# Logit pieces kept out of every third pair on GpSimd, and one small negation moved from GpSimd to ACT

**Profiler page.** The page is one execution under the profiler, slowest core; times in us unless marked ns, Lnnn a source line. Parts: engine busy times, 40 slices in busy tenths (PEclk is TensorE's granted clock), DMA queues, the critical chain, the costliest instruction groups (busy, mean ns, idle before and its releaser), DMA issues.

```text
span 1149.7 us, 26362 instructions
## 1 busy us (share of the span) xinstructions
PE 966.0 (84%) x7780; PEld 710.4 (62%) x7781; DVE 961.1 (84%) x2102; ACT 776.7 (68%) x2055; POOL 725.1 (63%) x1204
## 2 busy tenths in 40 slices
PE   7999999999999999999857642122779999999994
PEld 6988888888888888888523221112645555555552
DVE  4999999999999999999777777888867777777773
ACT  3569998898888988889774355514655555555552
POOL 6777778687786877868349960000056666676664
PEclk9999999999999999999887775566879999999998
DMA  5547767677777767767484100000045555455541
GB/s 172 161 133 238 254 226 252 227 256 243 233 243 237 257 228 248 240 225 253 161 320 145 71 1 0 0 0 0 5 139 169 166 169 165 158 173 171 167 148 42
DMA packets 59325, 192.45 MB, mean 167 GB/s; under 512 B 10462, under 2 KB 10462, under 8 KB 59232
## 3 DMA queue, kind: packets, MB, share of 16 engines
q1 hardware_dynamic: 42912, 143.30, 37.3%
q0 software_dynamic: 16320, 47.98, 13.0%
HBM read 103.43 MB, written 93.32 MB: 171 GB/s over the span
## 4 chain that ended last, share of the span: by engine, by line
PE 44%; POOL 19%; DVE 16%; issue 14%; ACT 4%; POOLq 1%; DMA 1%; SPq 0%; DVEq 0%; ACTq 0%
PE bank L1412 6%; PE q_banks L1426 4%; PE q_banks L1427 4%; PE q_banks L1428 4%; PE bank L1450 3%; POOL big L630 3%; POOL y L471 3%; PE q_banks L1450 3%; POOL qT L595 2%; POOL qT L586 2%; PE bank L1623 2%; DVE y_pair L953 2%; PE q_banks L1645 2%; PE q_banks L1646 2%; PE q_banks L1647 2%
## 5 line engine op out<-in xcount | busy, mean ns | idle before, releaser
L1426 PE MATMUL q_banks<-w_hi,y_pair 128*128 128x200 f16 x1024 | 257.5, 251 | 5.2 <-DVE g_lo L977 4.0
L1428 PE MATMUL q_banks<-w_hi,y_pair 128*128 128x200 f16 x1024 | 257.5, 251 | 0.0
L1427 PE MATMUL q_banks<-w_lo,y_pair 128*128 128x200 f16 x1024 | 257.5, 251 | 0.0
L630 POOL DMA_INDIRECT big<-out_dram,idx_g x104 | 106.9, 1028 | 174.1 <-ACT idx_g L864 141.1
L686 ACT ACTIVATE y_pair<-bank 128x512 f16<-128x512 f32 x256 | 152.9, 597 | 65.8 <-PE bank L1412 62.5
L953 DVE TENSOR_TENSOR y_pair<-bank,y_pair 128x512 f16<-128x512 f32 x256 | 175.1, 684 | 25.8 <-ACT y_pair L686 25.0
L693 ACT ACTIVATE squares<-big,mvx 128x512 f16<-128x512 f32 x256 | 183.6, 723 | 13.2 <-DVE big L964 13.0
L1412 PE MATMUL bank<-ident,y 128*128 128x128 f32 x1024 | 156.1, 276 | 6.0 <-POOL y L471 5.5
L1412 PEld LDWEIGHTS bank<-ident,y 128*128 128x128 f32 x1024 | 124.5, 141 | 56.5 <-POOL y L471 15.3
L943 DVE BATCH_NORM_STATS2 stats<-big 128x6 f32<-128x512 f32 x220 | 150.1, 683 | 0.0
L621 POOL DMA_INDIRECT out_dram<-big,idx_s x100 | 102.3, 1023 | 71.7 <-issue 69.6
(11 more groups left out here) (300 smaller groups left out, 2580.7 us busy)
## 6 DMA issues: line engine op xcount, KB each, us to landing
big<-in_L_attn_x_dram SPq DMA_DIRECT2D x128, 512.0 KB, 4.4
out_dram<-big SPq DMA_DIRECT2D x128, 512.0 KB, 2.9
big<-in_L_ffn_experts_dram SPq DMA_DIRECT2D x8, 1024.0 KB, 5.3
big<-out_dram,idx_g POOLq DMA_INDIRECT x104, 3.4
out_dram<-big,idx_s POOLq DMA_INDIRECT x100, 2.8
big<-in_L_attn_wo_dram SPq DMA_DIRECT2D x2, 128.0 KB, 2.7
big<-in_L_attn_wq_dram SPq DMA_DIRECT2D x1, 128.0 KB, 2.6
big<-in_L_attn_wk_dram SPq DMA_DIRECT2D x1, 128.0 KB, 2.7
```

The source lines that it names most:

```text
L630: pool.indirect_dma_start(xg[:, j], None, rows, bass.IndirectOffsetOnAxis(ap=idx_g[:, j:j + 1], axis=0), bounds_check=B * N - 1, oob_is_er ...
L1426: nc.tensor.matmul(o, y_hi[:, k % 4, f], w_hi[:, c, w], start=c == 0, stop=False)
L1427: nc.tensor.matmul(o, y_hi[:, k % 4, f], w_lo[:, c, w], start=False, stop=False)
L1428: ins = nc.tensor.matmul(o, y_lo[:, k % 4, f], w_hi[:, c, w], start=False, stop=c == CH - 1)
```

**Timings so far.**

| what | before |
|---|---|
| time, median of 3 runs | 1148.98 us (1148.66 to 1149.12) |
| profiled execution, its own time | 1151.47 us |
| its span | 1149.7 us |
| TensorE (PE) busy over the span | 966.0 us, 84% |
| VectorE (DVE) / ACT / GpSimd (POOL) busy | 961.1 / 776.7 / 725.1 us |
| 150 to 250 us: PE, DVE, ACT, POOL busy | 97.8, 95.3, 88.8, 78.2 us of 100, granted clock 1.00 |
| L451 POOL, minus the mean, one tile | 232 ns, 56 times in 150 to 520 us |
| L552 POOL, one logit piece | 1091 ns |
| L707, L708 ACT, small results of the sum | 211 and 209 ns |

**Task.**

```python
def _layernorm(x, axis=-1, eps=1e-05):
    m = jnp.mean(x, axis=axis, keepdims=True)
    v = jnp.var(x, axis=axis, keepdims=True)
    return (x - m) / jnp.sqrt(v + eps)
...
    Q = jnp.einsum('bne,de->bnd', x, wq)      # K and V alike
    energy = jnp.einsum('bnd,bne->bde', K, V)
    context = jnp.einsum('bnd,bde->bne', Q, energy) * sqrt(3.0 / D)
    out = jnp.einsum('bnd,ed->bne', context, wo)
...
    gate_logits = jnp.einsum('bhnd,hde->bhne', xh, gate_w)
    gates = _sinkhorn(gate_logits)
...
    x = x + _L0_attn_ref(_layernorm(x, axis=-1), ...)
    x = x + _L0_ffn_ref(_layernorm(x, axis=-1), ...)
```

**Modification.** In pairs whose second tile has ACT's statistics, GpSimd does no logit piece after the pair; the piece comes after the next pair that has VectorE's statistics alone. In those pairs ACT also writes minus the mean of the second tile, into one of two columns of a new small tile, and GpSimd reads it there and computes minus the mean only of the first tile.

```diff
--- before.py
+++ after.py
@@ -222,6 +222,7 @@
         act_junk = win_list[:, 0:E // P].rearrange("p b l -> p (b l)")
         sum_x = sb("sum_x", [P, 1], F32)
         shift_x = sb("shift_x", [P, 1], F32)
+        minus_x = sb("minus_x", [P, 2], F32)
 
         x_v = x.rearrange("b (p g t) e -> b g p t e", p=P, t=2)
         o_v = out.rearrange("b (p g t) e -> b g p t e", p=P, t=2)
@@ -445,10 +446,12 @@
                     v, m, r = vpx[:, h, i:i + 1], nm[:, h, i:i + 1], rs[:, k:k + 1]
                     if i == 0:
                         pool.wait_ge(s_mv, dve_tiles(q, 1))
+                        nc.gpsimd.tensor_scalar(m, mvx[:, k, 0:1], -1.0, None, ALU.mult).then_inc(s_pool, 1)
                     else:
+                        n = act_tiles(q) % 2
+                        m = minus_x[:, n:n + 1]
                         pool.wait_ge(s_xv, act_tiles(q + 1))
-                    nc.gpsimd.tensor_scalar(v, mvx[:, k, 1:2], LN_EPS, SY ** -2, ALU.add, ALU.mult).then_inc(s_pool, 1)
-                    link(nc.gpsimd.tensor_scalar(m, mvx[:, k, 0:1], -1.0, None, ALU.mult), 1)
+                    link(nc.gpsimd.tensor_scalar(v, mvx[:, k, 1:2], LN_EPS, SY ** -2, ALU.add, ALU.mult), 1 - i)
                     link(nc.gpsimd.tensor_tensor(r, v, mhalf[:, 0:1], ALU.pow))
                     pool.wait_ge(s_T, k - 3)
                     nc.gpsimd.tensor_scalar(y0[:, k % 4], xr[:, q % RING, i], m, r, ALU.add, ALU.mult).then_inc(s_y, 1)
@@ -568,7 +571,7 @@
                 normalise(q)
                 if q >= START and (q - START) % PB == 0:
                     work = assemble((q - START) // PB)
-                if work:
+                if work and not second_by_act(q):
                     next(work, None)
             for _ in work:
                 pass
@@ -705,6 +708,8 @@
 
                 act.wait_ge(s_xs, act_tiles(q) + 1)
                 nc.scalar.activation(mvx[:, 2 * q + 1, 0:1], sum_x[:, :], ACT.Copy, scale=1.0 / E)
+                n = act_tiles(q) % 2
+                nc.scalar.activation(minus_x[:, n:n + 1], sum_x[:, :], ACT.Copy, scale=-1.0 / E)
                 nc.scalar.activation(shift_x[:, :], sum_x[:, :], ACT.Copy, scale=-E ** -1.5).then_inc(s_xm, 1)
 
             def x_variance(q):
```

**Predicted.** TensorE was taken to set the pace, with GpSimd's backlog costing it 4.9 us of waits. About 4 us was expected to go, with nothing counted for the added ACT instruction: 1144.8 us, range 1142.8 to 1148.6.

**Outcome.** Run time went down by 0.66%.

The kernel after takes 1141.23 us (median of 4 runs, 1141.07 to 1141.97), against 1149.01 us before (4 runs): a ratio of 0.9934, 95% interval 0.9917 to 0.9951. The profiled spans differ by more, 1149.7 against 1139.4 us, as the profiled execution before took 1151.47 us, 2.5 us over the median.

A forecast was written before the change was run, and what follows sets the result against it.

The forecast's parts named there:

- The cause: During each assembly GpSimd falls behind TensorE's 4.14 us step until TensorE waits for y: 4.9 us in 12 waits.
- 4.9 us is all that the change can win there: TensorE's 12 waits for y between 50 and 560 us sum to 4.9 us, taken as the most the change can win.
- the forecast of 4 us: Of TensorE's 4.9 us of waits for y, nearly all was expected to go, say 4 us.
- The sum for GpSimd: Every third pair loses its piece (1.1 us) and a negation (about 0.3 us), then takes about 4.0 us, under a step.
- The two pieces left over from the last batch: The last batch leaves two pieces for after the loop, where GpSimd has several steps to spare.
- Counting nothing for the added ACT instruction: 0.21 us on ACT every third pair, perhaps 0.1 to 0.2 us as a later second-transpose copy; counted as nothing.
- The feared outcome: ACT waits for variances in two batches; later copies delay VectorE, 36 times 0.1 to 0.2 us: 1152 us; chance slower 0.07.

**Why the prediction was wrong on the size, and right on the cause.**

**The cause was right.** The kernel became 7.8 us faster (1149.01 to 1141.23 us) because GpSimd, which normalises the tiles and also assembles the logits in pieces, no longer falls behind TensorE during an assembly. Before, ten pieces followed ten successive pairs, more than fitted into TensorE's undisturbed step of 4.14 us; TensorE then stood waiting for the normalised tile, in seventeen places, which cost 7.7 us with what followed. After the change not one of these places is late. With the pieces left out of every third pair and nothing else changed, the kernel took 1141.70 us, and the ninety steps from the first assembly to the last pair took 384.68 us, the same as with the whole change (384.69; 392.40 before).

**The step that failed: "4.9 us is all that the change can win there".** The prediction took the sum of TensorE's waits in the trace as the ceiling, and 4 us as the likely gain. The ninety steps gave 7.7 us. A wait row counts only the idle time after the end of the product before it, and leaves out the shortest, but TensorE normally starts the next instruction 0.16 us before that end: from the start of the last attention product to the start of the transposes it is 0.22 us when the tile is ready, and the product's row lasts 0.38 us. At 339 us this distance was 1.07 us, a loss of 0.85 us, shown as 0.69. In nine places the tile came a little late and no idle was shown at all; they cost 1.3 us. Measured from start to start, the seventeen late places cost 6.7 us, and the transposes behind them, each group slower by 0.06 us, 1.0 us more. That is the whole 7.7 us.

**A smaller error the other way.** 0.7 us of the 4.9 lay at 54 to 74 us, before any logit is assembled; those four waits are there after the change as before. The rows of the assemblies hold 4.2 us, and all of it went. That the forecast of 4 us comes near this figure is luck: the prediction named no reason for the 0.9 us that it took off.

**The sum for GpSimd was right.** A pair with ACT's statistics was forecast at about 4.0 us after the change and takes 3.84; GpSimd then waits for VectorE again. The two pieces left over from the last batch did no harm: their last instruction starts at 548.4 us, and the next assembly then waits 8.9 us for ACT's squares.

**Counting nothing for the added ACT instruction was right.** It moves the one behind it by 0.09 us; in the step that was read the last of the three small results ends at 350.12 us, and the copy of the transposed tile behind them starts at 350.13, 0.03 us after the transposes end. Without the instruction and with the pieces spread, the ninety steps last the same to 0.01 us.

**The feared outcome didn't come.** The prediction's way to a slower kernel was ACT waiting for a batch's variances, whose first piece falls on a skipped pair in two batches, and later copies delaying VectorE. No wait of ACT for GpSimd's variances appears between 50 and 560 us, and VectorE's waits for ACT's copies fell from 18.5 to 13.4 us.

**What the prediction left open.** It did not say which of the two parts mattered. With ACT writing minus the mean alone, and a piece after every pair, the kernel took 1144.59 us and won 5.2 us of the ninety steps in its profile, 4.2 us by the medians; the spreading alone won all 7.7. The two work on the same backlog, some 0.3 us in every third pair or a whole piece, and beside the second the first is worth nothing. With the pieces left out after other pairs than the costly ones (those with ACT's statistics), it took 1142.02 us and won 6.35 us of the ninety steps, since a costly pair between two large pieces still makes TensorE wait, three times, by some 0.4 us each from start to start (0.22 to 0.25 us in the rows; by the medians the kernel is 0.8 us slower than with the whole change, and the runs overlap). So what counts first is how much work GpSimd has over several pairs, and then where the peaks fall.

**What to carry to other kernels.**

Where a pipelined engine sets the pace, read its loss from start to start against a step in which nothing was late, not from its idle rows: here the rows showed 4.2 us in the assemblies where 7.7 us were lost. Background work hung on an in-order engine should be spread so that the sum over a few steps stays under the pace, and kept off the engine's costliest steps; before moving instructions to another engine, look whether spreading alone already does it. Two measures against the same backlog don't add.

**What the runs showed of the hardware that was not expected.**

- TensorE starts a float32 transpose 0.215 us after the start of a 512-column product whose row is 0.38 us long; in all seventeen places where it had waited, the four transposes took 0.49 or 0.50 us to the next start in place of 0.43 or 0.44.
- Three small ACT results of 0.21 us each, in a row and independent, start 0.09 us apart, so in the step that was read one more cost 0.09 us of ACT's time rather than 0.21.
- Small savings on the engine that falls behind counted almost in full: about 0.3 us off every third pair of GpSimd's work in the assemblies, about 1 us a batch, won 5.2 us over six batches in the profile (0.87 us a batch), 4.2 us by the medians (0.7 us).
